# Graph network and expert kernel: sorting one-hots shared between two engines, zeroing by transfers, norm weights split once, sine arguments on 128 partitions

## The chip, the cores and the metric

One Trainium2 chip, one core of it. The time is that of one execution on the device, in microseconds, from the first to the last instruction with what the launch adds around it.

## The reference, cut to what matters

The program is a graph network of four layers on 1250 nodes of 512 features with 20000 edges, followed by a mixture of experts. Attention of node n runs over the edges that leave it, so the kernel needs, for every pair (source, destination), how many edges join them. It turns that count into log(count), which is added to a dense 1250 x 1250 table of scores.

```python
src, dst = (edge_index[0], edge_index[1])
freqs = jnp.arange(1, NUM_FREQ + 1, dtype=x.dtype) * (2.0 * np.pi / BASE_PERIOD)
ph = noise_levels * freqs
emb = jnp.concatenate([jnp.sin(ph), jnp.cos(ph)], axis=-1)
cond = jax.nn.silu(emb @ f_w1 + f_b1) @ f_w2 + f_b2
for i in range(NUM_BLOCKS):
    y = _cond_layer_norm(x, cond, s1_w[i], s1_b[i], b1_w[i], b1_b[i])
    y = _sparse_attention(y, src, dst, wq[i], bq[i], wk[i], bk[i], wv[i], bv[i], wo[i], bo[i])
    x = x + y
    y = _cond_layer_norm(x, cond, s2_w[i], s2_b[i], b2_w[i], b2_b[i])
    y = jax.nn.relu(y @ m_w1[i] + m_b1[i]) @ m_w2[i] + m_b2[i]
    x = x + y
...
x = x + _L0_gnn_ref(_layernorm(x, axis=-1), edge_index, node_vec1, ...)
x = x + _L0_ffn_ref(_layernorm(x, axis=-1)[None], ...)[0]
```

## The kernel before

Three stages follow each other: `prepare` (L128), `attention_layers` (L665, a loop of four layers) and `experts`. `prepare` is one block in which each engine has its own program and waits on semaphores; the next stage starts on every engine only when all of them have left the block. The change lies in `prepare` alone. Its parts, in order of time:

- **Constants and positions** (L296 to L331 on GpSimd, L348 to L381 on VectorE). VectorE first sets the bias rows of `norm_raw` to 0 (L348, GpSimd the scale rows to 1 at L296), then waits for the edges (L349) and works out for each of the 20000 edges (125 partitions x 160 columns) its place in a sorted order: `chunk` and `place`.
- **The sort** (L384 to L393, L622 to L634). 160 steps, called chunks here. For chunk j VectorE writes three one-hot tables: `place_src` and `place_dst`, 125x128, each an `is_equal` against the place followed by a multiplication with the edge's source or destination, and `chunk_hot`, 125x232. TensorE multiplies `place_src` and `place_dst` by `chunk_hot` and sums over all chunks in two PSUM banks. The tables have 16 slots; VectorE may reuse eight of them when TensorE is done with them (`place_free`, L387). TensorE waits once for two chunks (L625).
- **Between** (L396 to L408). VectorE finds which block of the count table each group belongs to, sets the whole count table (128x12500) to 0 (L402), waits for the sort and copies its result.
- **The groups** (L492 to L519). 29 groups of eight one-hot pairs `src_hot` and `dst_hot` (L416, L418) on VectorE, 16 matmuls each on TensorE (L643), a copy from PSUM on ScalarE (L583), and two additions into the count table on VectorE (L428, L429). Side work is put between groups by number: on VectorE `freqs` after group 1, `arguments` of the sine after group 2 (L450 to L464, on 64x1250), `row_stats`, `gate_hidden`, `cond_low`, and four times `norm_low` (L489); on ScalarE the sine, the gate, `normalise` and four times `norm_high` (L568).
- **The tail** (L521 to L536, L598 to L607). For each of ten tiles of the table ScalarE computes max(count - 1, 0) and a logarithm (L602, L607), and VectorE a mask and the sum (L523, L529).

SyncE issues all transfers of this stage in the order of L257 to L290: the edges, the noise, small rows, after a wait for GpSimd (`zeroed`) the weights `f2`, 24 transfers of norm weights into three copies in `norm_raw`, the input x, then 17 transfers that zero the rows of the experts' input in DRAM.

## Time and profile before

| | us |
|---|---|
| median of 3 runs | 2617.76 (2614.19 to 2619.22) |
| the profiled execution | 2617.28 |
| its span, first to last instruction | 2615.5 |
| end of `prepare` (first instructions of the next stage) | 351.1 |
| VectorE busy in the whole span | 1844.2 (71%) |
| TensorE busy in the whole span | 2248.5 (86%) |

Times in rows are microseconds from the start of the span, durations in microseconds or, behind a bar, in nanoseconds as the row says. An instruction's duration in this trace overlaps with that of the next on its engine, so what one costs its engine is read from start to start of neighbours ("pitch" below). A row's idle time stands in square brackets with what ended it.

### The profile page before, as it was taken

To read this page: it belongs to the slowest core of one execution; us is meant where nothing else is said; L and a number is where in the kernel's file an instruction comes from. 1 tells how busy PE (TensorE), PEld (TensorE's weight loads), DVE (VectorE), ACT (ScalarE), POOL (GpSimd) and SP (SyncE) were. 2 spreads that over 40 slices of the span, in tenths; PEclk is the share of its full clock that TensorE was granted. 3 is DMA by queue.
4 is the path that set the end of the run, shared out by engine and by line. 5 is a ranking of instruction groups with operands and counts; after the bars stand their busy time and mean duration, and the time that the engine had idled before them with its cause. 6 is when DMAs were issued, how large, how long until landed. Compare 5 with 4: busy or idle time off the path is not lost. (4 is left out here: it accounts for less than half of the span.)

```text
span 2615.5 us, 52246 instructions
## 1 busy us (share of the span) xinstructions
PE 2248.5 (86%) x19965; PEld 1556.5 (60%) x19965; DVE 1844.2 (71%) x3840; ACT 1233.3 (47%) x1636; POOL 857.0 (33%) x495
## 2 busy tenths in 40 slices
PE   4647549999989999989999989999964999999995
PEld 2312227778547778547678547778532777777773
DVE  9999975556775556865556865556876677777775
ACT  0014246666216666216666216666211566666662
POOL 2002044445454445454445444445414000000003
PEclk9987769999999999999999999999985999999998
DMA  6000010000000000000000000000032777777775
GB/s 213 1 1 1 1 33 14 14 22 18 29 22 14 14 22 18 29 22 14 14 22 18 29 22 14 14 22 18 17 88 97 217 227 227 227 228 228 229 228 166
DMA packets 223198, 186.58 MB, mean 71 GB/s; under 512 B 15532, under 2 KB 179798, under 8 KB 222932
## 3 DMA queue, kind: packets, MB, share of 16 engines
q1 hardware_dynamic: 219732, 172.62, 21.5%
q0 software_dynamic: 3200, 10.24, 1.2%
q8 instruction: 188, 3.08, 0.5%
q14 instruction: 78, 0.64, 0.1%
HBM read 157.12 MB, written 25.70 MB: 70 GB/s over the span
## 5 line engine op out<-in xcount | busy, mean ns | idle before, releaser
L804 POOL TENSOR_TENSOR gnn_work<-gnn_work 128x1250 f16<-128x1250 f32 x160 | 409.3, 2568 | 509.7 <-ACT gnn_work L1111 509.7
L939 DVE CUSTOM_DVE_ANT_0 gnn_work<-gnn_psum,log_count 128x1250 f32<-128x1250 f32 x160 | 233.6, 1460 | 226.6 <-PE gnn_psum L100 217.8
L100 PE MATMUL moe_bank<-moe_rowsT,moe_w_gu 128*128 128x256 f16 x3264 | 365.9, 273 | 4.6 <-issue 3.1
L100 PEld LDWEIGHTS moe_bank<-moe_rowsT,moe_w_gu 128*128 128x128 f16 x3264 | 318.0, 98 | 50.6 <-issue 7.2
L100 PE MATMUL gnn_psum<-gnn_qk 128*128 128x512 f16 (+1 forms) x1440 | 285.5, 345 | 47.1 <-issue 26.9
L1103 ACT ACTIVATE gnn_work<-gnn_work,gnn_shift 128x1250 f32<-128x1250 f32 x160 | 213.4, 1334 | 198.3 <-DVE gnn_shift L942 198.3
L100 PE MATMUL gnn_psum<-gnn_v,gnn_pT 128*128 128x128 f16 x4800 | 292.2, 220 | 0.0
L100 PEld LDWEIGHTS gnn_psum<-gnn_v,gnn_pT 128*128 128x128 f16 x4800 | 274.4, 98 | 0.0
L100 PEld LDWEIGHTS gnn_psum<-gnn_qk 128*128 128x128 f16 x1440 | 133.6, 99 | 171.4 <-issue 33.4
L100 PE MATMUL gnn_psum<-gnn_yT,gnn_w_qkv 128*128 128x512 f16 (+1 forms) x1152 | 215.4, 348 | 8.1 <-issue 8.1
L100 PE MATMUL gnn_psum<-gnn_w_o,gnn_work 128*128 128x512 f16 x960 | 215.7, 380 | 3.4 <-DVE gnn_work L1049 3.4
L1243 PE MATMUL gnn_psum<-gnn_ident_half,gnn_work 128*128 128x128 f16 x3200 | 205.0, 220 | 8.3 <-ACT gnn_pT L1094 6.9
L1111 ACT ACTIVATE gnn_work<-gnn_work 128x1250 f16<-128x1250 f32 x160 | 199.2, 1245 | 12.4 <-PE gnn_psum L1243 1.5
L1243 PEld LDWEIGHTS gnn_psum<-gnn_ident_half,gnn_work 128*128 128x128 f16 x3200 | 188.5, 98 | 16.4 <-issue 11.6
L1552 POOL DMA_INDIRECT moe_x<-slot_rows_out,moe_index x10 | 10.7, 1070 | 545.7 <-DMA slot_rows_out<-moe_o_rows 540.0
L100 PE MATMUL moe_bank<-moe_w_down,moe_actT 128*128 128x512 f16 x816 | 180.6, 382 | 2.5 <-DVE moe_actT L1706 2.5
L1094 ACT ACTIVATE gnn_pT<-gnn_psum 128x1024 f16<-128x1024 f16 x160 | 162.1, 1013 | 38.0 <-PE gnn_psum L1243 38.0
L643 PE MATMUL pre_bank<-dst_hot,src_hot 128*128 128x314 f16 x464 | 112.3, 392 | 76.7 <-DVE dst_hot L418 70.6
L100 PEld LDWEIGHTS gnn_psum<-gnn_yT,gnn_w_qkv 128*128 128x128 f16 x1152 | 113.0, 100 | 105.9 <-issue 19.8
L1069 ACT ACTIVATE gnn_yT<-gnn_psum 128x512 f16<-128x512 f32 x90 | 52.0, 596 | 248.5 <-PE gnn_psum L1182 248.4
L955 DVE COPY gnn_pT<-gnn_psum 128x1536 f16<-128x1536 f16 x160 | 153.2, 958 | 19.0 <-PE gnn_psum L1243 19.0
L912 DVE SCALAR_TENSOR_TENSOR gnn_qk<-gnn_psum,gnn_qk_bias,gnn_qk 128x512 f16<-128x512 f32 (+1 forms) x96 | 62.6, 652 | 147.3 <-ACT gnn_qk L1076 147.3
(273 smaller groups left out, 3778.4 us busy)
## 6 DMA issues: line engine op xcount, KB each, us to landing
moe_raw<-in_L_ffn_gate_up_proj SPq DMA_DIRECT2D x272, 256.0 KB, 3.3
moe_raw<-in_L_ffn_down_proj SPq DMA_DIRECT2D x68, 512.0 KB, 4.3
slot_rows_in<-zero_rows SPq DMA_DIRECT2D x17, 512.0 KB, 14.8
moe_rows<-slot_rows_in SPq DMA_DIRECT2D x17, 512.0 KB, 5.4
slot_rows_out<-moe_o_rows SPq DMA_DIRECT2D x34, 256.0 KB, 3.3
gnn_raw<-in_L_gnn_m_w SPq DMA_DIRECT2D x8, 1024.0 KB, 5.2
gnn_raw<-in_L_gnn_wq SPq DMA_DIRECT2D x16, 256.0 KB, 3.0
gnn_raw<-in_L_gnn_wk SPq DMA_DIRECT2D x16, 256.0 KB, 3.3
```

The source lines that it names most:

```text
L100: ins = pe.matmul(out, stationary(a, k), moving(b, k), start=k == 0 and i == 0, stop=k == n_k - 1 and i == len(PASSES) - 1)
L643: ins = pe.matmul(pair_bank[n % 2][i][:, 0:HOT_W], src_hot[:, slot, i * P:(i + 1) * P], dst_hot[:, slot, :], start=u == 0, stop=u == CHUNK ...
L804: pool.tensor_tensor(parts[:, t % NP, 1, 0:NODES], probs[:, t % NP, 0:NODES], parts[:, t % NP, 0, 0:NODES], ALU.subtract).then_inc(S["e_lo ...
L912: dve.scalar_tensor_tensor(qk[:, w, 1, c0:c0 + cn], s_bank[c][:, 0:cn], qk_bias[:, w:w + 1], qk[:, w, 0, c0:c0 + cn], ALU.add, ALU.subtrac ...
L939: dve.tensor_tensor_reduce(probs[:, t % NP, 0:NODES], scores, log_count[:, t, :], 1.0, 2 * MASKED, ALU.add, ALU.max, slot).then_inc(S["bes ...
L955: dve.tensor_copy(pT_flat[:, t % 2, FULL * P:], turned[:, FULL * P:]).then_inc(S["p_lo"], 1)
L1069: act.activation(yT[:, 0, :, t * P:(t + 1) * P], bank[b][:].rearrange("p (k n) -> p k n", k=KT), ACT.Copy).then_inc(S["y_hi"], 1)
L1094: act.activation(pT_flat[:, t % 2, 0:FULL * P], turned[:, 0:FULL * P], ACT.Copy).then_inc(S["p_hi"], 1)
L1103: act.activation(probs[:, i % NP, 0:NODES], probs[:, i % NP, 0:NODES], ACT.Exp, bias=shift[:, i % 2:i % 2 + 1], scale=SCORE, accum_out=tot ...
L1111: act.activation(parts[:, i % NP, 0, 0:NODES], probs[:, i % NP, 0:NODES], ACT.Copy).then_inc(S["e_hi"], 1)
L1243: ins = pe.transpose(turned[:, j * P:(j + 1) * P], parts[:, t % NP, j // TILES, b * P:(b + 1) * P], ident_half[:])
L1552: pool.indirect_dma_start(first_rows[0:n, t, :], None, rows_out[0:(MOE_TILES - 1) * SLOTS, :], bass.IndirectOffsetOnAxis(ap=index[0:n, 0, ...
```

## The change

- In the sort three chunks of four (all but j % 4 == 3) get one table `place_hot` (125x128, `is_equal` alone) from VectorE. ScalarE makes `place_src` and `place_dst` of it, one ACTIVATE each with a per-partition scale. TensorE waits for each chunk, and for ScalarE's work where it did it.
- The count table and the norm rows are set to 0 by 18 transfers from `zero_rows`, issued by SyncE ahead of the 17 that zero the experts' rows; VectorE's memset goes. VectorE waits for these 18 before the first addition.
- Norm weights come once, on 68 partitions in 8 transfers; ScalarE takes their high part before its sort work, VectorE the low part after group 3, and 26 transfers at the end of SyncE's program put them into `norm_stack`.
- The sine's arguments lie on 128 partitions x 625. `freqs` moves from group 1 to the very start of VectorE's program.
- The first two of ten max(count - 1, 0) go from ScalarE to VectorE.

```diff
@@ SyncE
+            for h in range(2):
+                sp.dma_start(noise[64 * h:64 * h + 64, :], io["node_vec1"][h * DST_HALF:(h + 1) * DST_HALF, :]...
+                sp.dma_start(f1[64 * h:64 * h + 64, :], io["L0_gnn_f_w1"]).then_inc(noise_in, 16)
...
-            sp.wait_ge(raw_set, 2)
             for m, name in enumerate(("s1", "b1", "s2", "b2")):
-                for r in range(3):
...
+                sp.dma_start(norm_raw[0:NORM_W, m, :], io[f"L0_gnn_{name}_w"].rearrange("l c d -> (l c) d")
+                             ).then_inc(norm_in, 16)
+                sp.dma_start(norm_raw[NORM_W:, m, :], io[f"L0_gnn_{name}_b"]).then_inc(norm_in, 16)
...
-            sp.wait_ge(zeroed, 10)
+            sp.wait_ge(zeroed, 11)
+            for c in range(0, TILES * NODES, SLOT_GROUPS * D):
+                sp.dma_start(flat_counts[:, c:c + cn], zero_rows[:, 0:cn]).then_inc(counts_zeroed, 16)
+            for m in range(0, LAYERS * MATS + 2, 4):
+                sp.dma_start(norm_stack[:, m:m + mn, :], zero_halves[0:NROWS, 0:mn * D]...).then_inc(counts_zeroed, 16)
...
+            sp.wait_ge(counts_zeroed, 16 * ZERO_LOADS)
+            sp.wait_ge(norm_split_ready, 2)
+            for r in range(3):
+                part = r // 2
+                for l in range(LAYERS):
+                    sp.dma_start(stack[32 * r + 1:32 * r + 1 + COND, l], norm_split[COND * l:COND * (l + 1), part])...
+                    sp.dma_start(stack[32 * r:32 * r + 1, l], norm_split[NORM_W + l:NORM_W + l + 1, part])...
@@ GpSimd
-            pool.memset(raw[:, :, 0:MATS:2, :], 1.0).then_inc(raw_set, 1)
+            pool.iota(freq_row[:], [[1, 1]], base=1, channel_multiplier=1).then_inc(columns_ready, 1)
...
+            pool.memset(one_rows[:], 1.0).then_inc(zeroed, 1)
@@ VectorE
-            dve.memset(raw[:, :, 1:MATS:2, :], 0.0).then_inc(raw_set, 1)
+            dve.wait_ge(columns_ready, 1)
+            ... (freqs, ten small instructions)
             for j in range(ECOLS):
...
-                dve.tensor_scalar(place_src[:, slot, :], columns[0:EP, 0:P], place[:, j:j + 1], src_in[:, j:j + 1],
-                                  ALU.is_equal, ALU.mult)
-                dve.tensor_scalar(place_dst[:, slot, :], columns[0:EP, 0:P], place[:, j:j + 1], dst_in[:, j:j + 1],
-                                  ALU.is_equal, ALU.mult)
+                if on_act(j):
+                    dve.tensor_scalar(place_hot[:, slot, :], columns[0:EP, 0:P], place[:, j:j + 1], None, ALU.is_equal)
+                else:
+                    (place_src and place_dst as before)
...
-            dve.memset(counts, 0.0).then_inc(counts_zeroed, 1)
...
+            def norm_low():
+                dve.wait_ge(norm_split_ready, 1)
+                dve.tensor_tensor(norm_split[:, 1], norm_raw[:], norm_split[:, 0], ALU.subtract)...
...
+            def clamp(t):
+                dve.tensor_scalar(at_least_1[:, t, :], counts[:, t, :], -1.0, 0.0, ALU.add, ALU.max)...
...
@@ ScalarE
+            act.wait_ge(norm_in, 16 * 2 * MATS)
+            act.activation(norm_split[:, 0], norm_raw[:], ACT.Copy).then_inc(norm_split_ready, 1)
+            for j in range(ECOLS):
+                slot = j % (2 * SORT_BLK)
+                if on_act(j):
+                    act.wait_ge(placed, j + 1)
+                    act.activation(place_src[:, slot, :], place_hot[:, slot, :], ACT.Copy, scale=src_in[:, j:j + 1])
+                    act.activation(place_dst[:, slot, :], place_hot[:, slot, :], ACT.Copy, scale=dst_in[:, j:j + 1]
+                                   ).then_inc(scaled, 1)
@@ TensorE
-                if j % 2 == 0:
-                    pe.wait_ge(placed, j + 2)
+                pe.wait_ge(placed, j + 1)
+                if on_act(j):
+                    pe.wait_ge(scaled, sum(on_act(i) for i in range(j + 1)))
```

## Rows read from the trace of the kernel before

**Rows 1.** Waits over 0 to 340 us: engine, line, what for, total, times, longest

```profile
PEld pre_bank L627 <- DVE chunk_hot L392: 69.7, 80, 10.2
```

**Rows 2.** Windows of 20 us: busy PE, PEld, DVE, ACT, POOL, granted clock, DMA share, GB/s

```profile
40.00:60.00 20.00, 14.94 (x65) 6.83 (x64) 20.00 (x96) 0.00 (x0) 0.00 (x0) 1.00 1.03 415
60.00:80.00 20.00, 14.98 (x64) 6.71 (x63) 20.00 (x96) 0.00 (x0) 0.00 (x0) 1.00 0.21 51
...
300.00:320.00 20.00, 13.31 (x56) 4.85 (x54) 19.95 (x61) 2.90 (x8) 0.00 (x0) 0.78 0.00 0
```

**Rows 3.** Timeline of VectorE, start to sort's end: start, duration, engine, line, operation

```profile
1.74 3.47 DVE L348 MEMSET norm_raw<- 96x4096 f32 x1 [1.74 <-PEq L1908]
...
22.57 0.32 DVE L388 TENSOR_SCALAR place_src<-columns,place,src_in 125x128 f16<-125x128 f16 x1
...
23.02 0.27 DVE L392 TENSOR_SCALAR chunk_hot<-columns,chunk 125x232 f16<-125x232 f16 x1
23.21 0.31 DVE L388 TENSOR_SCALAR place_src<-columns,place,src_in 125x128 f16<-125x128 f16 x1
...
124.14 0.44 DVE L397 TENSOR_TENSOR reached<-columns,group_first 1x290 f32<-1x290 f16 x1
...
128.30 10.47 DVE L402 MEMSET log_count<- 128x12500 f32 x1 [2.55 <-issue]
138.70 0.32 DVE L404 COPY sorted_src<-pre_bank 128x232 f32<-128x232 f32 x1
```

**Rows 4.** Timeline of VectorE in the groups

```profile
143.27 0.28 DVE L416 TENSOR_SCALAR src_hot<-columns,sorted_src 128x256 f16<-128x256 f16 x1
143.47 0.36 DVE L418 TENSOR_SCALAR dst_hot<-columns,sorted_dst,sorted_weight 128x314 f16<-128x314 f16 x1
...
147.49 0.80 DVE L428 TENSOR_TENSOR log_count<-packed,log_count 128x624 uint16 x1
...
154.11 0.81 DVE L428 TENSOR_TENSOR log_count<-packed,log_count 128x624 uint16 x1
...
167.37 0.79 DVE L428 TENSOR_TENSOR log_count<-packed,log_count 128x624 uint16 x1
...
172.56 0.79 DVE L428 TENSOR_TENSOR log_count<-packed,log_count 128x624 uint16 x1
...
267.57 0.79 DVE L428 TENSOR_TENSOR log_count<-packed,log_count 128x624 uint16 x1
...
275.17 0.80 DVE L428 TENSOR_TENSOR log_count<-packed,log_count 128x624 uint16 x1
```

**Rows 5.** Timeline of ScalarE: a pair with a bias operand, one with a scale operand

```profile
177.06 0.66 ACT L553 ACTIVATE at_least<-pre_bank,f1b 16x512 f32<-16x512 f32 x1
177.63 0.66 ACT L555 ACTIVATE logs<-pre_bank,f1b 16x512 f32<-16x512 f32 x1
...
210.78 0.72 ACT L576 ACTIVATE g<-g,rstd 128x512 f32<-128x512 f32 x1
211.41 0.70 ACT L573 ACTIVATE g<-g,minus_mean 128x512 f32<-128x512 f32 x1
```

**Rows 6.** Timeline of TensorE's matmuls in the sort

```profile
91.49 0.40 PE L629 MATMUL pre_bank<-chunk_hot,place_dst 125*128 125x232 f16 x1
91.68 0.40 PE L627 MATMUL pre_bank<-chunk_hot,place_src 125*128 125x232 f16 x1
```

**Rows 7.** Timeline of TensorE's weight loads in a group, where VectorE was ahead

```profile
218.53 0.88 PEld L643 LDWEIGHTS pre_bank<-dst_hot,src_hot 128*128 128x128 f16 x4 [0.17 <-DVE dst_hot L418]
```

**Rows 8.** Timeline of SyncE's queue: issue of the first norm weights

```profile
16.87 0.42 SPq L276 DMA_DIRECT2D norm_raw<-in_L_gnn_s_w  x1
```

**Rows 9.** Timeline of ScalarE in the tail

```profile
324.70 1.25 ACT L607 ACTIVATE logs<-at_least 128x1250 f32<-128x1250 f32 x1
325.86 1.32 ACT L602 ACTIVATE at_least<-log_count,minus_one 128x1250 f32<-128x1250 f32 x1
...
347.25 1.25 ACT L607 ACTIVATE logs<-at_least 128x1250 f32<-128x1250 f32 x1
```

More of the change, by code:

```diff
@@ L169, in prepare @@
         columns = sb("columns", [P, PAD], F16)
+        place_hot = sb("place_hot", [EP, 2 * SORT_BLK, P], F16)
         place_src = sb("place_src", [EP, 2 * SORT_BLK, P], F16)
@@ L181, in prepare @@
         logs = sb("logs", [P, 2, NODES])
-        noise, turns = (at_least_1[0:2 * FREQS, i, :] for i in range(2))
+        noise, turns = (at_least_1[:, i, 0:DST_HALF] for i in range(2))
         sig, hidden = logs[0:COND, 0, :], logs[0:COND, 1, :]
-        linear = turns[0:COND]
+        linear = at_least_1[0:COND, 1, :]
         cond_raw = sb("cond_raw", [NROWS, NODES])
-        freq_row = sb("freq_row", [2 * FREQS, 1], I32)
-        freq = sb("freq", [2 * FREQS, 4])
-        f1 = sb("f1", [2 * FREQS, COND])
+        freq_row = sb("freq_row", [4 * FREQS, 1], I32)
+        freq = sb("freq", [4 * FREQS, 4])
+        f1 = sb("f1", [4 * FREQS, COND])
         f1b = sb("f1b", [COND, 1])
@@ L205, in prepare @@
             "p (a i n c) -> p a i n c", a=2, i=2, c=2)
-        raw = norm_raw[:].rearrange("c (l m) d -> c l m d", m=MATS)
+        stack = norm_stack[:, 0:LAYERS * MATS, :].rearrange("c (l m) d -> c l m d", m=MATS)
+        zero_halves = zero_rows[:].bitcast(F16)
+        NORM_W = LAYERS * COND
+        ZERO_LOADS = -(-TILES * NODES // (SLOT_GROUPS * D)) + -(-(LAYERS * MATS + 2) // 4)
+        HIDDEN_PARTS = [(h, c0, cn) for h in range(2) for c0, cn in ((0, 512), (512, DST_HALF - 512))]
         edges_in = sem("edges_in")
@@ L224, in prepare @@
         placed = sem("placed")
+        scaled = sem("scaled")
         place_free = sem("place_free")
@@ L346, in step @@
                 dve.wait_ge(edge_step, at)
-            dve.memset(raw[:, :, 1:MATS:2, :], 0.0).then_inc(raw_set, 1)
+            dve.wait_ge(columns_ready, 1)
+            dve.tensor_copy(freq[:, 0:1], freq_row[:]).then_inc(freq_step, 1)
+            dve.wait_ge(freq_step, 1)
+            for q in range(1, 4):
+                dve.tensor_scalar(freq[32 * q:32 * q + 32, 0:1], freq[32 * q:32 * q + 32, 0:1], float(FREQS * q), None,
+                                  ALU.subtract).then_inc(freq_step, 1)
+            dve.memset(freq[:, 2:4], 0.0).then_inc(freq_step, 1)
+            dve.wait_ge(freq_step, 5)
+            dve.tensor_scalar(freq[:, 1:2], freq[:, 0:1], 2.0 * np.pi / BASE_PERIOD, None, ALU.mult
+                              ).then_inc(freq_step, 1)
+            for q in (1, 3):
+                dve.memset(freq[32 * q:32 * q + 32, 2:3], 0.25).then_inc(freq_step, 1)
+                dve.memset(freq[32 * q:32 * q + 32, 3:4], np.pi / 2).then_inc(freq_step, 1)
             dve.wait_ge(edges_in, 32)
@@ L500, in _ @@
                     add(n - 1, at)
-                if n == 1:
-                    freqs()
                 if n == 2:
                     arguments()
+                if n == 3:
+                    norm_low()
                 if n == 5:
@@ L512, in _ @@
                     cond_low()
-                if n == 16:
-                    dve.memset(norm_stack[:, LAYERS * MATS:, :], 0.0)
-                if n in (20, 22, 24, 26):
-                    norm_low((n - 20) // 2)
             at = dve.value_load(block_of[0:1, GROUPS - 1:GROUPS], min_val=0, max_val=4 * (SRC_SETS - 1) + 1)
@@ L519, in _ @@
             dve.wait_ge(added, GROUPS)
+            def clamp(t):
+                dve.tensor_scalar(at_least_1[:, t, :], counts[:, t, :], -1.0, 0.0, ALU.add, ALU.max
+                                  ).then_inc(clamped, 1)
             def table(t):
@@ L601, in _ @@
                     act.wait_ge(logged, t - 1)
-                act.activation(at_least_1[:, t % 2, :], counts[:, t, :], ACT.Relu, bias=minus_one[:, 0:1]
-                               ).then_inc(clamped, 1)
+                    act.activation(at_least_1[:, t % 2, :], counts[:, t, :], ACT.Relu, bias=minus_one[:, 0:1]
+                                   ).then_inc(clamped, 1)
                 act.wait_ge(clamped, t + 1)
@@ L654, in _ @@
                     pe.wait_ge(sin_ready, 1)
-                    for c, (c0, cn) in enumerate(CHUNKS):
-                        pe.matmul(cond_bank[c][0:COND, 0:cn], f1[:], noise[:, c0:c0 + cn], start=True, stop=True
+                    for i, (h, c0, cn) in enumerate(HIDDEN_PARTS):
+                        pe.matmul(cond_bank[i][0:COND, 0:cn], f1[64 * h:64 * h + 64, :],
+                                  noise[64 * h:64 * h + 64, c0:c0 + cn], start=True, stop=True
                                   ).then_inc(cond_mm, 1)
```

89 lines of the change are left out of this document (43 added, 46 removed).

## The prediction

> **What bounds the kernel now.** I read the windows first, then the waits, then the timeline of the engine that is full. The windows show VectorE busy 20.00 of 20 us in the sort and 19.95 in the groups, while TensorE has 13 to 15 and ScalarE next to nothing [rows 2]. The waits say the same from the other side: TensorE's weight load of the sort waited 80 times for VectorE's last table of a pair of chunks, 69.7 us in all [rows 1]. So until the tail `prepare` is as long as VectorE's program, and since the next stage starts on all engines behind it, a microsecond taken off there is one off the total, and nothing behind 351.1 us changes. The profiled execution took 2617.28 us, 0.5 below the median of the runs shown; the sum is made against it. About 0.2% (5 us) is what a measurement of this kernel can tell from no change.
>
> **The sort, as it is.** From the first chunk to the copy of the result VectorE needs 22.57 to 138.70, 116.1 us [rows 3]. In it: 160 chunks to 124.14, 101.6 us or 0.635 a chunk; four small instructions, 124.14 to 128.30 less an idle stretch of 2.55 with no releaser, 1.6 us; those 2.55; and the memset of the count table, 10.4 by starts [rows 3].
>
> **The sort, VectorE's share after.** In a chunk two tables with multiplication cost 0.45 (22.57 to 23.02) and `chunk_hot` 0.19 (23.02 to 23.21) [rows 3]. `place_hot` has one scalar operand as `chunk_hot` has, and 128 columns for 232. `src_hot`, of the same kind with 256 columns, has a pitch of 0.20 [rows 4], so some 0.3 ns a column and 0.16 for 128; its ends are 0.13 and 0.19. A chunk shared with ScalarE costs 0.16 + 0.19 = 0.35. 120 of them and 40 as before: 42.0 + 25.4 = 67.4 us. With the 1.6 of small instructions 69.0 would pass to the copy.
>
> **The sort, ScalarE's share after.** 240 ACTIVATEs of 125x128, each with a per-partition scale. None of this size and kind is in the trace. Nearest is L576, also with a scale operand and from SBUF: 0.63 from start to start at 512 columns [rows 5]. The logarithm on 1250 columns has 1.16 [rows 9], so a column costs some 0.8 ns ((1.16 - 0.57) / 738, with L553's 0.57 at 512 [rows 5]). That gives 0.32 for 128 columns from L576 and 0.26 from L553, which reads PSUM and has a bias operand. I take 0.31, near the row of the same kind. 240 x 0.31 = 74.4 us: more than VectorE's 67.4, so **ScalarE sets the sort's pace**. To this come 0.5 until the first table is there, and 1.1 at the end for the last ScalarE chunk's matmuls, the last chunk and the release: 76.0 for what was 116.1, **40.1 us saved**. VectorE is let at most 16 chunks ahead and is done with its last one some 6 us before that end, so the 1.6 of small instructions and, if it comes again, the 2.55 idle stretch lie under ScalarE's work; without this cover they would cost 4.2.
>
> What the row shows of this choice: VectorE makes a scaled table for 0.22, ScalarE for 0.31 [rows 3, 5]. The Trainium skill speaks against the move (ScalarE: Activation LUTs, Rules for kernel authors): multiplication belongs on VectorE, not on ScalarE. It counts one engine's time, and here two share the work while one was idle; the same page (What ACT_TABLE_LOAD costs) has 279 ns + 0.833 ns a column for one pointer operand, less 93 ns overlap, 0.293 here by an estimate from that page, and by it the sort would be 4.1 us shorter than in my sum.
>
> **The sort, TensorE's share after.** Two matmuls a chunk at a pitch of 0.19 [rows 6], 0.38 a chunk, 61 us in all, below both. New is that it waits for each chunk, for ScalarE's chunks twice. In a group where VectorE was ahead four weight loads with a wait between them took 0.88, 0.22 each [rows 7], a pitch that leaves no visible price for a wait that is already met; the price is 0 to 0.1 a chunk. At 0.1 it is 0.48 a chunk, 77 us, which is again the pace of ScalarE.
>
> **Before the sort.** VectorE's memset of 3.47 goes [rows 3], `freqs` comes: 1.43 in the groups (147.49 to 154.11 is 6.62, a plain group 167.37 to 172.56 is 5.19 [rows 4]) and four more small instructions, 1.9. Net 1.6 at most; but VectorE then meets the wait for the edges, whose landing no row shows, since the memset hid it. Between 0 and 1.6: 1.3. ScalarE's first work is now the high part of the norm weights, which waits for 8 loads; the 120 scaled chunks are queued behind it, and TensorE and `place_free` behind those. Before, the first of 24 such loads was issued at 16.87 [rows 8], after a wait for GpSimd, whose program is now 3 us shorter. 8 issues from there at the latest are done near 21.5 and landed near 24; I expect both some 6 us earlier, ahead of the first chunk. If not, the sort starts up to 4 us late on ScalarE; this is the upper bound of that wait.
>
> **Zeroing by transfers.** 13 transfers for the counts are 6.4 MB, 5 for the norm rows 1.8 MB. The transfers that zero the experts' rows moved 415 GB/s while VectorE and TensorE did as many instructions (96 and 65) as in the next window without them (96 and 64) [rows 2]. 8.2 MB at that rate are 20 us, at half of it 40; issued from about 15, they end by 60. They are wanted at the first addition, after the sort and one group, near 105. Cost nothing, with 45 us of cover. The experts' rows, behind them in the queue, are wanted after `attention_layers`. The 26 transfers at the end start after group 3, near 125, and have 150 us.
>
> **The groups.** `freqs` leaves: 1.4. `arguments`: 154.11 to 167.37 less 5.19 is 8.07 for eight instructions [rows 4]; half the columns leave half of what is not fixed, and the fixed part of one is below 0.19, the pitch of a short one [rows 3]: (8.07 - 1.5) / 2 + 1.5 = 4.8, 3.3 saved. Ends: 4.0 saved with no fixed part, 1.7 if each costs 0.80 as L428's 624 columns do [rows 4]. `norm_low`: 267.57 to 275.17 less 5.19 is 2.41 [rows 4], four times; the new one has as many columns and comes once, 7.2 saved. A small memset goes as well (not counted). The gate has four parts for three on ScalarE and TensorE, both idle there. Sum **11.9 us**. What is late next is again VectorE: 16 matmuls of a group take at most 4.2 of TensorE's 5.19 even at the lowest granted clock seen, about 0.65.
>
> **The tail.** ScalarE sets it: the ten logarithms start 2.51 apart (324.70 to 347.25 in nine steps), 1.16 of it the logarithm, 1.35 max(count - 1, 0) [rows 9]. Two of the latter go to VectorE, which makes the first beside ScalarE's table load and the second beside the first logarithm. **2.7 us saved** (1.4 if the table load comes behind the wait).
>
> **Sum.** 40.1 + 1.3 + 11.9 + 2.7 = 56.0, so 2617.3 - 56.0 = **2561.3 us**.
>
> **Rivals.** (1) *VectorE stays the bound*: ScalarE's table costs 0.28 or less (L553's price is 0.26). Then 69.0 to the copy, up to 71.6 with the idle stretch: 2554 to 2557. For it: the bias row, the short source type. Against: the scale row. (2) *The hand-over sets the pace*: a chunk passes VectorE, ScalarE and TensorE, and if TensorE, now waiting per chunk, can't load weights ahead it pays load and matmul in a row, about 0.55 a chunk, 88 us, 14 more than my 74: 2573 to 2577. For it: each wait of TensorE in the trace is followed by a weight load, not preceded by one [rows 7]. Against: 16 slots let it run behind. (3) *Slower than before*: ScalarE's price for a short ACTIVATE with scale and semaphore. Outside the sort's pace 16 us are saved, so the sort would have to take 132 us, 0.54 for each of the 240; at 0.60, 144 + 1.6, the time is 2630. From 0.54 on it decides. Only the absence of such a row speaks for it. (4) *The zeros or norm loads come late*, or ScalarE loses a few us at the start: 2564 to 2570.
>
> **How the numbers follow.** Forecast (ScalarE's pace, 2557 to 2566) 0.55; rival 1, 0.20; rival 4, 0.10; rival 2, 0.12; rival 3, 0.02; 0.01 for no effect. The range takes rivals 1 and 4 and the upper side of my own case: 2550 to 2572. Faster by over 0.2%: 0.97; within 0.2%: 0.01; slower: 0.02.
>
> **What would show it.** In the changed kernel's trace: ScalarE full in the sort with pitches near 0.31 and VectorE waiting for `place_free` (forecast), or VectorE without idle time and a mean chunk of 0.42 (rival 1), or TensorE's weight loads busy or waiting with both others idle (rival 2). The copy of the sort's result should start near 97, a group with no side work last 5.2, `arguments` take 4.8, `norm_low` once 2.4, the tail's logarithms begin 1.4 after the last addition, and `prepare` end near 295. I am wrong if the first addition waits for transfers, if ScalarE starts its scaling after 25 us, or if the stages behind `prepare` change their length by over 3 us.

## The result, and the profile after

The changed kernel takes 2520.72 us (median of 4 runs, 2519.86 to 2521.67); the kernel before took 2617.57 beside it. The ratio is 0.9632, 95% interval 0.9615 to 0.9648: faster by 96.9 us. The profiled execution has a span of 2519.1 us, 96.4 less than before. The forecast was 2561.3 us with a range of 2550 to 2572, so the time lies 29 us below the range. Its sign was right, its size was not. By the two traces the forecast is some 40 us off: 6.0 of that lie in `prepare`, 34.5 behind it.

| stretch, by the two traces | before | after | saved | forecast |
|---|---|---|---|---|
| start to the first table of the sort | 22.57 | 21.31 | 1.3 | 1.3 |
| the sort, first table to the copy of its result | 116.1 | 71.4 | 44.7 | 40.1 |
| groups, to the end of the last addition | 183.3 | 169.2 | 14.1 | 11.9 |
| tail, to the end of `prepare` | 29.3 | 27.4 | 1.9 | 2.7 |
| **`prepare`** | 351.3 | 289.3 | **62.0** | 56.0 |
| `attention_layers`, to TensorE's first matmul of `experts` | 1599.1 | 1561.6 | **37.5** | 0 |
| `experts`, TensorE's first to last matmul | 640.0 | 643.0 | -3.0 | 0 |

**The sort.** The windows of the changed kernel, columns as in [rows 2]:

```profile
40.00:60.00 20.00, 14.50 (x93) 6.51 (x92) 20.00 (x108) 20.00 (x69) 0.00 (x0) 1.00 1.03 346
60.00:80.00 20.00, 14.52 (x92) 6.61 (x93) 20.00 (x108) 20.00 (x70) 0.00 (x0) 1.00 0.57 199
```

VectorE, alone at 20.00 of 20 before, now shares its place with ScalarE, idle before. Transfers move 199 to 346 GB/s beside them, and both stay full. The timeline of VectorE, answering to [rows 3]:

```profile
4.44 0.59 DVE L392 TENSOR_SCALAR src<-edges 125x160 int32<-125x160 int32 x1 [2.09 <-DMA edges<-in_dst]
...
21.31 0.25 DVE L431 TENSOR_SCALAR place_hot<-columns,place 125x128 f16<-125x128 f16 x1
21.48 0.27 DVE L437 TENSOR_SCALAR chunk_hot<-columns,chunk 125x232 f16<-125x232 f16 x1
21.67 0.25 DVE L431 TENSOR_SCALAR place_hot<-columns,place 125x128 f16<-125x128 f16 x1
...
90.53 0.17 DVE L446 CAST block_of<-block_sum 1x29 int32<-1x29 f32 x1
92.70 0.40 DVE L448 COPY sorted_src<-pre_bank 128x232 f32<-128x232 f32 x1 [2.00 <-PE pre_bank L666]
```

and that of ScalarE, of which the trace before had no such row:

```profile
15.65 1.91 ACT L579 ACTIVATE norm_split<-norm_raw 68x2048 f16<-68x2048 f32 x1 [6.24 <-DMA norm_raw<-in_L_gnn_b_b]
21.78 0.40 ACT L584 ACTIVATE place_src<-place_hot,src_in 125x128 f16<-125x128 f16 x1 [4.22 <-DVE chunk_hot L437]
...
60.34 0.38 ACT L584 ACTIVATE place_src<-place_hot,src_in 125x128 f16<-125x128 f16 x1
60.63 0.39 ACT L585 ACTIVATE place_dst<-place_hot,dst_in 125x128 f16<-125x128 f16 x1
...
91.57 0.39 ACT L585 ACTIVATE place_dst<-place_hot,dst_in 125x128 f16<-125x128 f16 x1
```

A table costs ScalarE 0.292 us: (91.57 - 21.78) / 239 steps. Its last one starts 1.1 us before the copy. VectorE is done at 90.70 and waits 2.00 us for TensorE, which waits for that last table of ScalarE's. The waits over 0 to 290 us, answering to [rows 1], show TensorE waiting for both engines now:

```profile
PEld pre_bank L664 <- DVE chunk_hot L437: 47.6, 95, 9.7
...
PE pre_bank L664 <- ACT place_dst L585: 18.9, 42, 9.7
```

**The transfers that zero** are issued by 33.8 us (timeline of SyncE's queue, changed kernel). The first addition starts at 101.57 with no idle time ahead of it:

```profile
15.37 12.68 SPq L296 DMA_DIRECT2D log_count<-zero_rows  x13
28.09 5.71 SPq L299 DMA_DIRECT2D norm_stack<-zero_rows  x5
```

**The groups**, the additions on VectorE that answer to [rows 4], changed kernel:

```profile
101.57 0.80 DVE L472 TENSOR_TENSOR log_count<-packed,log_count 128x624 uint16 x1
...
106.76 0.80 DVE L472 TENSOR_TENSOR log_count<-packed,log_count 128x624 uint16 x1
...
117.07 0.80 DVE L472 TENSOR_TENSOR log_count<-packed,log_count 128x624 uint16 x1
...
124.47 0.80 DVE L472 TENSOR_TENSOR log_count<-packed,log_count 128x624 uint16 x1
```

A group lasts 5.19 as before; `arguments` add 10.31 - 5.19 = 5.12, `norm_low` 7.40 - 5.19 = 2.21, once.

**The tail**, ScalarE's timeline, answering to [rows 9]:

```profile
262.81 1.28 ACT L643 ACT_TABLE_LOAD   x1 [2.83 <-DVE at_least L548]
264.10 2.38 ACT L643 ACTIVATE logs<-at_least 128x1250 f32<-128x1250 f32 x2
...
285.28 1.25 ACT L643 ACTIVATE logs<-at_least 128x1250 f32<-128x1250 f32 x1
```

**Behind `prepare`.** The page's list of queues has a line that changes much though the change did not aim at it. It is a queue that brings instructions to an engine, first before, then after:

```profile
q8 instruction: 188, 3.08, 0.5%
```

```profile
q8 instruction: 117, 1.92, 0.3%
```

71 packets of 16.4 KB (3.08 MB / 188) are gone. (A second instruction queue, q14, goes from 78 packets to 64. In experiments 1 and 2 it stays at 78 in the kernel before and at 64 or 65 in the changed one, whether the passes are short or long, so it is another matter.) Where the 71 went, the passes of the inner loop of `attention_layers` show. VectorE begins each with the copy of a bias; in the kernel before:

```profile
440.54 0.15 DVE L904 COPY gnn_qk_bias<-bias_cols 128x1 f32 x1
...
511.00 0.15 DVE L904 COPY gnn_qk_bias<-bias_cols 128x1 f32 x1
```

and in the changed kernel, the pass after that:

```profile
444.41 0.15 DVE L942 COPY gnn_qk_bias<-bias_cols 128x1 f32 x1
...
509.66 0.15 DVE L942 COPY gnn_qk_bias<-bias_cols 128x1 f32 x1
```

From copy to copy that is 70.5 before and 65.3 after. Each layer has two such passes, its second and third; the eight together, 561.3 before and 521.9 after, gave 39.4 us. The rest of the two stages lost some 5 us. The waits of one such pass (440.5 to 511), columns as in [rows 1], and the instruction queue in it, kernel before:

```profile
DVE gnn_work L939 <- PE gnn_psum L100: 16.2, 9, 6.4
...
PEld gnn_psum L100 <- issue: 5.3, 7, 3.6
...
PE gnn_psum L100 <- issue: 3.5, 1, 3.5
...
q8 instruction: 9, 0.15, 1.0%
```

The same pass (379.2 to 444.3) in the changed kernel, where the matmuls and weight loads of L100 have no wait on "issue" at all:

```profile
DVE gnn_work L977 <- PE gnn_psum L100: 10.9, 9, 2.6
...
q8 instruction: 2, 0.03, 0.2%
```

VectorE waits 5.3 us less for TensorE's scores, and that is the whole gain of the pass. The branch that closes a pass on TensorE shows where the time was. It is recorded twelve times, three in each layer, of which two jump back; duration in ns, least, median and most, before and after:

```profile
L1302 PEldq COMPARE_BRANCH  x12: 82/4064/4446, 461.3 to 1773.1; - x12
```

```profile
L1340 PEldq COMPARE_BRANCH  x12: 76/210/244, 400.0 to 1672.2; - x12
```

A jump back takes 3.9 to 4.4 us in the kernel before and 0.21 to 0.24 in the changed one, 32 us over the eight. The windows above, from VectorE's copy to its next, begin some 21 us ahead of TensorE's own pass, and the 2 packets of the second come ahead of TensorE's branch at 400.0. From one such branch to the next, which is a whole second or third pass of TensorE's, 8 to 10 packets come in the kernel before and none in the changed one: that is where the 71 went.

TensorE's program of this loop is the same in both kernels: 1603 recorded instructions a pass. What differs is where it lies: 124 more instructions stand ahead of it. 120 of them are waits: TensorE now waits for each chunk of the sort and a second time for those of ScalarE, and the second waits are instructions of their own. The other four are two weight loads and two matmuls, since the gate has four parts for three. My theory from here, which the experiments test: TensorE fetched its loop's instructions anew in each pass before, and does no longer, since the loop now lies otherwise against the packets in which they come. Rival: the shorter passes come from something else in the change, such as the norm rows or the data laid out otherwise.

### The profile page after: what moved, and what is told of

The parts are those of the page before. It is cut to its first block and busy times, and to the rows that moved or that the text cites. A ratio compares the mean times of both kernels' runs of the same rounds, so it can differ in the third digit from the quotient of the medians.

```text
span 2519.1 us, 52519 instructions
## 1 busy us (share of the span) xinstructions
PE 2215.0 (88%) x19967; PEld 1538.7 (61%) x19967; DVE 1792.9 (71%) x3720; ACT 1295.7 (51%) x1873; POOL 842.4 (33%) x495
## 5 line engine op out<-in xcount | busy, mean ns | idle before, releaser
L100 PE MATMUL moe_bank<-moe_rowsT,moe_w_gu 128*128 128x256 f16 x3264 | 366.8, 274 | 4.5 <-issue 3.1
L100 PEld LDWEIGHTS moe_bank<-moe_rowsT,moe_w_gu 128*128 128x128 f16 x3264 | 318.5, 98 | 51.0 <-issue 7.2
L100 PE MATMUL gnn_psum<-gnn_qk 128*128 128x512 f16 (+1 forms) x1440 | 280.1, 340 | 20.2 <-DVE gnn_best L977 16.1
L100 PE MATMUL gnn_psum<-gnn_v,gnn_pT 128*128 128x128 f16 x4800 | 292.1, 219 | 0.0
L100 PEld LDWEIGHTS gnn_psum<-gnn_v,gnn_pT 128*128 128x128 f16 x4800 | 274.4, 98 | 0.0
L100 PE MATMUL gnn_psum<-gnn_yT,gnn_w_qkv 128*128 128x512 f16 (+1 forms) x1152 | 215.1, 347 | 8.1 <-issue 8.1
L100 PE MATMUL gnn_psum<-gnn_w_o,gnn_work 128*128 128x512 f16 x960 | 215.7, 379 | 3.5 <-DVE gnn_work L1087 3.5
L100 PEld LDWEIGHTS gnn_psum<-gnn_qk 128*128 128x128 f16 x1440 | 132.5, 98 | 140.0 <-DVE gnn_best L977 21.6
L1281 PEld LDWEIGHTS gnn_psum<-gnn_ident_half,gnn_work 128*128 128x128 f16 x3200 | 188.5, 98 | 16.4 <-issue 11.6
L100 PE MATMUL moe_bank<-moe_w_down,moe_actT 128*128 128x512 f16 x816 | 180.6, 381 | 2.5 <-DVE moe_actT L1744 2.5
L100 PEld LDWEIGHTS gnn_psum<-gnn_yT,gnn_w_qkv 128*128 128x128 f16 x1152 | 113.1, 100 | 105.6 <-issue 19.1
L1717 DVE SCALAR_TENSOR_TENSOR moe_w_gu<-moe_raw,moe_w_gu 128x1024 f16<-128x1024 f32 x136 | 162.1, 1221 | 0.0
## 6 DMA issues: line engine op xcount, KB each, us to landing
slot_rows_in<-zero_rows SPq DMA_DIRECT2D x17, 512.0 KB, 11.9
```

What stands on the lines that cost most here:

```text
L100: ins = pe.matmul(out, stationary(a, k), moving(b, k), start=k == 0 and i == 0, stop=k == n_k - 1 and i == len(PASSES) - 1)
L1281: ins = pe.transpose(turned[:, j * P:(j + 1) * P], parts[:, t % NP, j // TILES, b * P:(b + 1) * P], ident_half[:])
L1717: dve.scalar_tensor_tensor(lo, raw[:, c % RING], W_SCALE, hi, ALU.mult, ALU.subtract).then_inc(S["w_ready"], 1)
```

## The experiments

None of these kernels leaves a part of the computation out. The instructions called fillers are increments of a semaphore on which nobody waits any more, and compute nothing.

**1. Only the instructions.** The kernel before with 124 fillers on TensorE, and the changed kernel with 132 more:

```diff
@@ TensorE, kernel before + 124; the changed kernel got 2 x 66 at the same places
             pe.wait_ge(ident_ready, 2)
+            for _ in range(62):
+                pe.sem_inc(ident_ready, 1)
...
+            for _ in range(62):
+                pe.sem_inc(ident_ready, 1)
```

> The kernel before with 124 semaphore increments more in TensorE's program of the first stage, at points where TensorE idles; nothing else changes. Theory A (instruction fetch): the 34 us that attention_layers and experts lost between the two kernels come from where TensorE's loop over heads lies in its instruction stream, which the change moved on by 124 instructions. Then this kernel takes 2617.5 - 34 = about 2583 us, its second and third heads of a layer last 65.2 us instead of 70.5, the 16 KB instruction packets of queue 8 fall from 188 to about 117, and prepare still ends at 351. Theory B (the work itself: data in another place, or another state of the chip when the stage is entered): 2617, heads 70.5.

> The changed kernel with 132 such increments more, so that TensorE's loops lie 256 instructions behind those of the kernel before. Theory A, with a period of 256 instructions (the 16 KB of one instruction packet at 64 bytes each): heads of 70.5 us again and 2520.7 + 34 = about 2555 us. Theory B: 2521, heads 65.2.

Measured: the kernel before with fillers takes 2587.61 us, ratio 0.9884 (0.9867 to 0.9900). It is 30 us faster for 124 instructions that do nothing, although its first table came 3.5 us later (26.10). The changed kernel with 132 more takes 2559.56, 0.9775 (0.9759 to 0.9791), 39 us slower than without. The same two lines of the waits and the queue in a pass (446 to 511.5) of the kernel before with 124 fillers:

```profile
DVE gnn_work L943 <- PE gnn_psum L100: 11.0, 9, 2.6
...
q8 instruction: 2, 0.03, 0.2%
```

and in a pass (381.5 to 452) of the changed kernel with 132:

```profile
DVE gnn_work L981 <- PE gnn_psum L100: 16.7, 9, 5.8
...
PE gnn_psum L100 <- issue: 3.4, 1, 3.4
...
q8 instruction: 9, 0.15, 0.9%
```

The short pass of the changed kernel came into the old one, and the long pass of the old one into the new; the jumps back moved with them, 0.21 to 0.24 us in the first and 4.0 to 4.4 in the second. The rival falls: nothing else of the change was touched.

**2. Where the switch lies.** The same fillers in other numbers: 64 in the kernel before, and 60, 92, 116, 128 and 200 in the changed one.

> The kernel before with 64 increments in TensorE's program instead of 124. Of 124 and of 256 (0 and 256 refetch, 124 and the changed kernel don't) it is only known that somewhere in each half the loop's place becomes good and bad again. The loop over heads has 1603 TensorE instructions, 6.3 packets of 256, so it touches 7 packets from 190 of 256 places and 8 from the other 66. If the loop stays in place whenever it touches 7, a shift of 64 is good unless the kernel before lies in the first two of those 66 places: heads of 65.2 us, about 117 packets, prepare longer by some 2 us, total 2617.6 - 35 + 2 = 2585. If what counts is something else that only the larger shift gives: 2619, heads 70.5.

> The changed kernel with 116 semaphore increments in TensorE's program of the prepare stage, which compute nothing. TensorE's inner loop over heads then begins at its 3765th recorded instruction, 181 behind a multiple of 256. Theory (an instruction packet holds 256 instructions; the body of 1603 instructions touches 7 of these blocks when it begins at most 189 behind a multiple of 256, and 8 when it begins later; 7 stay with the engine from pass to pass and 8 do not): 65.1 us per pass of the second and third heads, 117 packets on the instruction queue, total 2521 to 2528, as the unfilled changed kernel plus the 2 to 4 us that the fillers cost in prepare. Rival (what matters is the mere count of instructions ahead of the loop, or the loop's distance to something else, with 132 fillers just past it): nothing ties the switch to 189, and 70 us per pass with 188 or 189 packets and 2558 to 2562 is as likely here.

> The same with 128 increments: the loop begins at 3777, 193 behind a multiple of 256. Theory (over 189 the body touches an eighth block): 70 us per pass, 188 to 189 packets, total 2557 to 2562, some 35 us more than with 116 although only 12 instructions that compute nothing were added. Rival: as for 116 fillers, both alike.

> The changed kernel with 200 semaphore increments in TensorE's program of the prepare stage, which compute nothing: the inner loop begins near recorded instruction 3849, 9 behind a multiple of 256 and thus in the row of 4 (the kernel before with 64 fillers), 64 and 65, which had the short passes. Theory (what decides is the loop's start modulo the 256 instructions of a packet, short up to some value between 65 and 181, long from there to 255): short again, 65.1 us per pass, 117 packets, total 2524 to 2532 with up to 8 us for the fillers. Rival (from some count of instructions between 3649 and 3765 on the loop is slow, whatever the block): 70 us per pass, 189 packets, total 2558 or more.

> The same with 60 increments: the loop begins near 3709, 125 behind a multiple of 256, in the middle of the open stretch between 65 (short) and 181 (long). Theory (start modulo 256): either short (about 2522 to 2526) or long (about 2553 to 2558), nothing between; it halves the stretch in which the switch lies. Rival (the loss grows with the position): passes between 66 and 69 us and packets between 117 and 189.

> The same with 92 increments: near 3741, 157 behind a multiple of 256. Theory (start modulo 256): short or long, and long if 60 fillers were long; it narrows the stretch further. Rival (the loss grows with the position): passes between those with 60 and with 116 fillers.

Measured, ordered by where the loop's first branch, the one that closes its first pass, stands among TensorE's recorded instructions, less the last multiple of 256 (the pass is the mean of the eight; packets are those of the instruction queue in the whole execution):

| kernel | position | modulo 256 | us a pass | packets | us |
|---|---|---|---|---|---|
| before + 64 | 3588 | 4 | 65.2 | 116 | 2584.35 |
| changed + 200 | 3848 | 8 | 65.2 | 117 | 2534.46 |
| before + 124 | 3648 | 64 | 65.2 | 117 | 2587.61 |
| changed | 3649 | 65 | 65.2 | 117 | 2520.72 |
| changed + 60 | 3708 | 124 | 65.2 | 120 | 2533.54 |
| changed + 92 | 3740 | 156 | 65.2 | 117 | 2522.12 |
| changed + 116 | 3764 | 180 | 69.8 | 189 | 2556.71 |
| changed + 128 | 3776 | 192 | 70.0 | 189 | 2557.57 |
| before | 3525 | 197 | 70.2 | 188 | 2617.57 |
| changed + 132 | 3782 | 198 | 70.1 | 189 | 2559.56 |

Many fillers also cost time of their own: with 200 the first table of the sort comes 7.0 us later and the sort lasts 2.7 longer, so the total of that kernel says less than its passes.

My bound of 189 fell: with 180 the pass is long. The switch to long lies between 156 and 180, and the one back between 198 and 4 behind the next multiple. That the place within a stretch of 256 instructions decides held: 200 fillers lead past the next multiple and the pass is short again, with 132 it is long, which a mere count can't give.

Why it decides is not shown. A packet has 16.4 KB, and a loop of 1603 recorded instructions touches seven blocks of 256, or eight where it starts more than 189 behind a multiple (7 x 256 - 1603 = 189). In the expectations I took the position for the loop's start. It is its closing branch, and the start lies 1602 instructions ahead of it, 131 behind a multiple in the kernel before and 255 in the changed one. Counted so, all four kernels with long passes touch seven blocks and four of the six with short passes touch eight, the reverse of my theory. It could hold only if 76 to 99 instructions that the trace does not record stood ahead of the loop, and no run tests that. That the place of the closing branch decides, and not the number of blocks, fits as well. What the traces do show: in a long pass 8 to 10 packets come, enough for the whole loop, and in a short one none.

The Trainium skill (Runtime: NRT & Kernel Launch, Instruction fetch mechanics) has instructions come in blocks of 16 KiB, 256 instructions, eight of them on TensorE, and a taken branch whose target isn't in the current window of two pages force a fetch. The size agrees with the packets of 16.4 KB, and the fetch at a taken branch with the jumps of 3.9 to 4.4 us and the 3.5 us of "issue" behind them. A window of two pages does not agree for TensorE: in the short passes the branch jumps back 1602 instructions, over six blocks, in 0.21 to 0.26 us and without a packet.

With 60 fillers another 16 us went elsewhere in `attention_layers` (1577.4 us for 1561.6). VectorE's first passes of the layers are longer, 60.5 to 61.9 for 57.5 to 58.4 in the second to the fourth, with 3 packets more in all. From the jump that closes a layer to the next layer's first such branch TensorE takes 88.1 to 88.6 us for 83.9 to 84.8, three times, which is some 12 of the 16 us, and that jump itself takes 4.7 to 5.3 us for 3.4 to 3.8. Whether it is the place of the longer loop over layers stays open.

**3. The sort without ScalarE.** All chunks on VectorE, the rest of the change as it is, 120 fillers to keep the loop's place (position 3648):

```diff
         def on_act(j):
-            return j % 4 != 3
+            return False
```

> The changed kernel with all scaled one-hots made on VectorE, as before, and 120 increments in TensorE's program in place of the 120 second waits that fall away. My theory of the sort (ScalarE's pace of 0.292 a table, 240 tables, against 160 chunks of 0.635 on VectorE): from the first table to the copy of the sort's result 101.6 + 1.6 = 103.2 to 104 instead of 71.4, total 2521 + 32 = 2553, heads still 65.2. Rival: part of the gain of the sort is not ScalarE's help but TensorE's faster matmuls or its wait for single chunks: then 2540 or less.

Measured: 2553.02 us, 0.9752 (0.9733 to 0.9770). The sort lasts 103.3 us (22.23 to 125.50) for 71.4, so sharing it is worth 31.9 us. The first table comes 0.9 later, as it does by 0.6 to 1.8 in the kernels with 58 to 66 fillers ahead of it. The expectation's rival falls: 103.3 is VectorE's 160 x 0.635 and 1.6, so none of the gain is left for TensorE.

**4. The memset back on VectorE.** The 13 transfers go, VectorE sets the counts to 0 behind its last table:

```diff
-            for c in range(0, TILES * NODES, SLOT_GROUPS * D):
-                sp.dma_start(flat_counts[:, c:c + cn], zero_rows[:, 0:cn]).then_inc(counts_zeroed, 16)
...
+            dve.memset(counts, 0.0).then_inc(freq_step, 1)
```

> The changed kernel with the count table set to 0 by VectorE's memset between sort and groups, as before, and without the 13 transfers that did it. If the transfers are free, all of the memset comes back: VectorE is done with its small instructions 2.0 us before the sort's result is there, so 10.4 - 2.0 = 8.4 us, 2529, and 2532 if the idle stretch of 2.55 us ahead of the memset comes with it. Rival: the transfers cost VectorE, ScalarE or TensorE something in the sort; then less, 2525 or below.

```profile
93.25 10.47 DVE L444 MEMSET log_count<- 128x12500 f32 x1 [2.54 <-issue]
103.66 0.32 DVE L446 COPY sorted_src<-pre_bank 128x232 f32<-128x232 f32 x1
```

Measured: 2534.71 us, 0.9683 (0.9667 to 0.9699), the copy 11.0 us later. The row (VectorE's timeline of this kernel) has the memset's 10.4 and the same idle stretch of 2.54 us without a releaser that stood ahead of it in [rows 3]: it belongs to the memset. Of 13.0 us, 2.0 went under VectorE's wait at the sort's end, so the transfers are worth 11.0. With the 31.9 of ScalarE these are 42.9 of the sort's 44.7. The rest is that wait: the kernel of experiment 3 has none, and its sort is 12.9 us shorter than that of the kernel before, which is memset and idle stretch in full. The total rose by 14.0, 2.7 more than was expected with the idle stretch: 3.4 of the 14.0 lie in `attention_layers` (1565.0 us for 1561.6), within what that stage varies by (see experiment 6).

**5. Half the chunks.** ScalarE gets every second chunk instead of three of four (`return j % 2 == 0`, 40 fillers).

> The changed kernel with two chunks of four scaled on ScalarE instead of three, and 40 increments in TensorE's program for the 40 second waits that fall away. Theory: the pace is the larger of VectorE's and ScalarE's work. ScalarE then has 160 tables of 0.292, 46.7 us; VectorE 80 x 0.354 + 80 x 0.635 = 79.1, and 1.6 of small instructions: 80.7 from the first table to the copy instead of 71.4, total 2520.7 + 9.3 = 2530. Rival: at three of four it is the hand-over between three engines that sets the pace; with fewer hand-overs the loss is then smaller than 9.3, 2525 or less.

Measured: 2530.47 us, 0.9657 (0.9631 to 0.9683). The sort lasts 80.6 us (21.32 to 101.92); by VectorE's prices 80 x 0.35 + 80 x 0.635 + 1.6 = 80.4. VectorE sets the pace, ScalarE is 70% busy. With three of four both engines are full, and ScalarE's end decides by 2 us. All chunks on ScalarE were not tried; 320 tables at 0.292 would be 93 us.

**6. The tail and the groups.** The changed kernel's tail is paced by ScalarE. I took its max(count - 1, 0) away (log(count + 1e-12) under the same mask; `minus_one` holds 1e-12 in these kernels), and VectorE's first two with it. A logarithm of one column ahead of the wait for the last addition brings the table load forward. In a second kernel I also let ScalarE multiply four of eight `dst_hot` in each group:

```diff
@@ ScalarE, tail
-                act.activation(at_least_1[:, t % 2, :], counts[:, t, :], ACT.Relu, bias=minus_one[:, 0:1]
-                                   ).then_inc(clamped, 1)
...
-                act.activation(logs[:, t % 2, :], at_least_1[:, t % 2, :], ACT.Ln, bias=1.0).then_inc(logged, 1)
+                act.activation(logs[:, t % 2, :], counts[:, t, :], ACT.Ln, bias=minus_one[:, 0:1]).then_inc(logged, 1)
@@ ScalarE, groups (second kernel)
+                for u in range(SCALED_IN_GROUP):
+                    act.activation(dst_hot[:, n % 2 * CHUNKS_IN_GROUP + u, :], dst_plain[...], ACT.Copy,
+                                   scale=sorted_weight[:, c:c + 1]).then_inc(scaled, 1)
```

> The changed kernel with another tail, to see whether a faster one pays: the logarithm is taken of count + 1e-12 directly, without max(count - 1, 0), which the mask makes equal where a count is 0; the table load is brought forward by a logarithm of one column before the wait for the last addition. ScalarE's part falls from 2.51 to 1.16 a tile, so VectorE with 0.73 + 1.37 a tile sets the pace: 1.3 + 10 x 2.15 = 22.8 us from the last addition to the end of prepare, instead of 27.2: 2520.7 - 4.4 = 2516. If ScalarE's table load stays behind the wait: 2518.

> The kernel after_tail with the same division of work in the groups: of the eight dst_hot of a group VectorE makes the first four unscaled and ScalarE multiplies them by the weight. VectorE saves the difference between two operations and one, about 0.275 - 0.21 = 0.065 a table, 116 tables: 7.5 us, 2509. ScalarE gets 4 x 0.45 = 1.8 us a group beside 0.66, of 5 us. Rival: the copy from PSUM, which now stands behind four scalings on ScalarE, comes too late for VectorE's addition, which takes 1 us or more from each of the 29 groups: 2535 or more.

Measured: 2529.02 us (0.9651, 0.9625 to 0.9677) and 2527.29 (0.9641, 0.9614 to 0.9669), both slower than the changed kernel: `prepare` ends at 297.5 and 292.2 for 289.3. The tail got worse. I had made the mask of tile t wait for its logarithm and left the sum of tile t - 1 behind it, so a tile was a chain of three on two engines, 3.58 us (ScalarE's timeline, tail alone):

```profile
270.60 1.34 ACT L633 ACTIVATE logs<-log_count,minus_one 128x1250 f32<-128x1250 f32 x1 [2.25 <-DVE log_count L555]
274.18 1.34 ACT L633 ACTIVATE logs<-log_count,minus_one 128x1250 f32<-128x1250 f32 x1 [2.25 <-DVE log_count L555]
```

The groups gave their share: the last addition starts at 255.3 for 260.4.

Then with the sum of tile t right behind its mask, again alone and with the groups:

```diff
                 table(t)
-                if t > 0:
-                    combine(t - 1)
-            combine(TILES - 1)
+                combine(t)
```

> The changed kernel with one logarithm of count + 1e-12 per tile in place of max(count - 1, 0) and log(x + 1); VectorE makes the mask of tile t and then at once its sum, so that the logarithm of tile t + 2 alone waits for the sum of tile t. Theory (in the first version of this tail the serial loop mask, logarithm, previous sum, next logarithm of 3.585 us per tile set the pace): the pace is now VectorE's mask and sum, about 2.2 us a tile, so ten tiles and the last sum end near 284 to 285 us instead of 289.3, and the total is 2515 to 2517 (ratio to the kernel before 0.961 to 0.962). Rival (a tile costs 2.5 whatever the order, since VectorE's two instructions on 1250 columns are slower than I take them): prepare ends at 289 or later and the total is 2520 or more. The heads stay at 65.1 us, as the position of TensorE's loop is unchanged at 3649.

> The same tail, and in the groups ScalarE multiplies four of the eight dst_hot tables by the edge weights. Both savings lie on VectorE's path and should add up: 5.1 us from the groups as measured with the first tail, so prepare ends near 279 to 280 and the total is 2510 to 2512 (ratio 0.959 to 0.960). Rival (ScalarE's side work in the groups and the added ACTIVATEs collide, or TensorE sets the pace of the groups): less than 2 us of it show and the total is 2514 or more.

VectorE's timeline, mended tail alone:

```profile
265.94 0.81 DVE L549 TENSOR_SCALAR log_count<-log_count 128x1250 f32<-128x1250 f32 x1
266.85 1.46 DVE L555 SCALAR_TENSOR_TENSOR log_count<-logs,log_count 128x1250 f32<-128x1250 f32 x1
268.23 0.80 DVE L549 TENSOR_SCALAR log_count<-log_count 128x1250 f32<-128x1250 f32 x1
```

Measured: a tile costs 2.29 us, VectorE is the bound, `prepare` ends at 287.1 and with the groups at 280.7, 2.2 and 8.7 us before the changed kernel. The totals are 2516.97 (0.9614, 0.9601 to 0.9627; 2515.68 to 2520.03) and 2517.01 (0.9613, 0.9599 to 0.9628; 2513.18 to 2519.80), 3.7 us below the changed kernel's. These are the lowest medians of the study, but their intervals overlap that of the changed kernel, and the groups' 6.4 us in `prepare` are not to be seen in the medians. The profiled executions have spans of 2518.0 and 2513.6. Expected for the end of `prepare` were 284 to 285 and 279 to 280: my 2.2 a tile was 0.1 short, 0.9 us in ten tiles, and the first tile starts 1.5 us behind the end of the last addition. Expected for the second total were 2510 to 2512, and that missed. `attention_layers` lasts 1563.8 and 1564.9 us in these two for 1561.6. Among kernels with short passes, the one with 60 fillers aside, that stage lasts 1561.1 to 1565.7 us and `experts` 639.9 to 643.6. Much of the first comes in steps of 1.7 us: on TensorE, from the last branch of the inner loop to the one that closes the layer, a layer takes either 165.0 or 166.7 us, in the kernel before as well. Why stays open.

## Why the prediction missed

- **The step that failed**: "a microsecond taken off there is one off the total, and nothing behind 351.1 us changes." The first half held, the second did not. I had weighed only data and waits. The change also lengthened TensorE's program by 124 instructions, moved its loop to a place from which it is not fetched again in each pass, and eight passes became 4.9 us shorter each: 39.4 us, of which some 5 went elsewhere, 3.0 of them in `experts`. None of my rivals had it. Put the loop back into its bad place and the changed kernel takes 2556.71 to 2559.56 us, within the range and 2 to 5 us below the forecast. That closeness is in part luck: even with 132 fillers `prepare` saves 3.9 us more than the sum had (it ends at 291.4), and `attention_layers` gives 1.9 of them back (1601.0 us for 1599.1). I had named "the stages behind `prepare` change their length by over 3 us" as what would show me wrong, and gave it no chance.
- **ScalarE sets the sort's pace** held, and 0.31 a table was the term mis-sized: 0.292, so 240 tables took 70.1 us instead of 74.4. The half microsecond in front (21.31 to 21.78) and the 1.1 behind were as said. The estimate from the Trainium skill (ScalarE: Activation LUTs, What ACT_TABLE_LOAD costs) was 0.293, 4.1 us less than my sum for the sort; the trace's 0.292 agrees with it. The rule of the Trainium skill (the same page, Rules for kernel authors) that multiplication belongs on VectorE would have cost 31.9 us here (experiment 3).
- **VectorE's share** held, 67.8 us for 160 chunks (21.31 to 89.09) against 67.4. The wait for `place_free` that I named as the sign did not come: VectorE was full to its end, and waited only there. Rival 1 was near, by 2 us of 71, and its price of 0.28 by 0.012.
- **TensorE's share**: no price of the waits was seen, as said, but the pitch of 0.19 was not its price any more (last section).
- **Before the sort**: 1.3 as forecast, though that was a pick between 0 and 1.6. The wait for the edges shows as 2.09 us. The norm weights' high part started at 15.65 and ended 3.8 us before the first table, so this side of rival 4 falls; the zeros had 40 us to spare and more, so the other does too.
- **The groups**: 14.1 for 11.9. `arguments` saved 2.95 (3.3 forecast), `norm_low` 4 x 2.41 - 2.21 = 7.4 (7.2), `freqs` 1.4 and the small memset 0.4. The remaining 1.9 is a wait that I had not seen in the trace of the kernel before. There one small GpSimd instruction took 14.54 us (timelines of GpSimd, ScalarE and VectorE, kernel before):

```profile
192.29 14.54 POOL L338 TENSOR_SCALAR minus_mean<-mv 128x10 f32<-128x10 f32 x1
...
210.03 0.72 ACT L573 ACTIVATE g<-g,minus_mean 128x512 f32<-128x512 f32 x1 [8.76 <-POOL rstd L340]
...
213.67 0.81 DVE L428 TENSOR_TENSOR log_count<-packed,log_count 128x624 uint16 x1 [1.92 <-ACT packed L583]
```

  and in the changed kernel 1.03:

```profile
144.24 1.03 POOL L368 TENSOR_SCALAR minus_mean<-mv 128x10 f32<-128x10 f32 x1
```

- **The tail**: 1.9 for 2.7. The table load came behind the wait for VectorE (262.81, idle 2.83), so of two max(count - 1, 0) only one was saved; 1.4 was my price for that case, and the logarithms began 0.5 sooner behind the last addition.
- **Rivals 2 and 3** fall with ScalarE's pitch of 0.292: it waits for nobody in the windows above, while TensorE waits for it.

## What to carry to other kernels

Before a stage is called untouched, compare the instruction queue's packets, the "issue" waits of each loop and the duration of its closing branch: adding or removing instructions ahead of a long loop on an engine can change each of its passes (here 4.9 us of 70), and so can shift any comparison of kernels that has nothing to do with it. A kernel whose loop lies badly can be mended by a few dozen instructions that do nothing (64 in the kernel before gave 0.9858, 0.9831 to 0.9885). Share one-hot work so that both engines end together, and price each side from a row of the same kind and size where there is one.

## What the runs showed of the hardware that was not expected

- **The loop and its packets**, as above: 8 to 10 packets in a pass of TensorE or none, 70 us or 65.2, a jump back of 4 us or 0.2, by where the loop lies within 256 instructions.
- **A granted clock of 1.00 that nothing stands behind.** In the sort before, matmuls of 232 columns start 0.19 us apart [rows 6], the 1.2 GHz level, while the windows show a granted clock of 1.00 [rows 2]. In the changed kernel they start 0.19 apart up to 28.2 us and 0.10 from 29.0, the 2.4 GHz level. The trace's records of the granted clock begin at 144.9 us in the kernel before and at 28.9 in the changed one, and a window ahead of the first record shows 1.00 all the same. So the 1.00 of [rows 2] over the sort says nothing of the clock there. The spacing of the matmuls does, and it changes where the records begin:

```profile
28.02 0.40 PE L664 MATMUL pre_bank<-chunk_hot,place_src 125*128 125x232 f16 x1
28.21 0.40 PE L666 MATMUL pre_bank<-chunk_hot,place_dst 125*128 125x232 f16 x1
...
29.04 0.26 PE L664 MATMUL pre_bank<-chunk_hot,place_src 125*128 125x232 f16 x1
29.14 0.26 PE L666 MATMUL pre_bank<-chunk_hot,place_dst 125*128 125x232 f16 x1
```

  Up to the switch TensorE had run such pairs at 0.19 with short pauses between them, as the kernel before did to the end of its sort. What switched it I did not try; it brought nothing, since TensorE was not the bound.
- **An idle stretch that goes with one instruction**: 2.55 and 2.54 us without a releaser ahead of the memset of 128x12500, in two kernels that have it, and none in the changed kernel, which does not. What the engine does in it stays open.
